# Moving r_new ahead of the rounded parts in the last Runge-Kutta stage, halving that stage's cubic, and two smaller reorderings

## The diff under test

In the last stage `r_new` comes ahead of the two `split_tanh`, with a wait of its own for the state of that stage; the cubic of the last stage is done in two halves as in the others; two pairs of GpSimd waits change places; the four `give_y` of a chunk go two and two to steps 1 and 2, at stages 1 and 2, where three went to step 1 (stages 1 to 3) and one to step 2 (stage 1).

```diff
@@ GpSimd
                 add(t["e0"], hd_of(step), r0, e0_ready)
+                pool.wait_ge(q_clipped, m)
                 pool.wait_ge(e0_ready, m)
-                pool.wait_ge(q_clipped, m)
                 add(t["base0"], q0_of(step), t["e0"], base_ready[0])
...
                     add(t["ru"], t["rz"], t["q1_v"], ru_ready)
+                    pool.wait_ge(ru_ready, m)
                     pool.wait_ge(q2_v_ready, m)
-                    pool.wait_ge(ru_ready, m)
                     add(t["rv"], t["ru"], t["q2_v"], rv_ready)
@@ VectorE
-            HALVED = (0, 1, 2)
-
-            def cubic(n, k, step, h, of):
-                if h == 0 or k not in HALVED:
+            def cubic(n, k, step, h):
+                if h == 0:
                     dve.wait_ge(sq_ready, n + 1)
                 if k == 0:
                     if h == 0:
                         dve.wait_ge(q_clipped, step + 1)
-                    ins = dve.scalar_tensor_tensor(of(a_ps), of(sq_ps), TOP_SQUARE if step else 3.0e38, of(q0_of(step)),
+                    ins = dve.scalar_tensor_tensor(half(a_ps, h), half(sq_ps, h), TOP_SQUARE if step else 3.0e38, half(q0_of(step), h),
                                                    ALU.min, ALU.mult)
                 else:
-                    ins = dve.scalar_tensor_tensor(of(a_ps), of(sq_ps), -LAST_EDGE if k == K - 1 else -3.0, of(q_at),
+                    ins = dve.scalar_tensor_tensor(half(a_ps, h), half(sq_ps, h), -LAST_EDGE if k == K - 1 else -3.0, half(q_at, h),
                                                    ALU.add, ALU.mult)
                 ins.then_inc(a_ready[h], 1)
...
                 for h in range(2):
-                    if k in HALVED and h == 0:
-                        dve.wait_ge(a_ready[0], len(HALVED) * step + HALVED.index(k) + 1)
-                    elif k in HALVED or h == 0:
-                        dve.wait_ge(a_ready[1], n + 1)
+                    dve.wait_ge(a_ready[h], n + 1)
...
-                    if c > 0 and s == 1 and k > 0:
-                        give_y(c - 1, k - 1)
-                    if c > 0 and s == 2 and k == 1:
-                        give_y(c - 1, J - 1)
+                    if c > 0 and s in (1, 2) and k in (1, 2):
+                        give_y(c - 1, 2 * (s - 1) + k - 1)
+                    if k == 3 and step + 1 < T:
+                        dve.wait_ge(q_ready[1], n + 1)
+                        dve.wait_ge(rv_ready, step + 1)
+                        with_q(r_new, R_GAIN[4], t["rv"], rn_ready)
                     split_tanh(n, 0)
                     split_tanh(n, 1)
                     if k == 0:
                         first_base(step)
-                    if k in HALVED:
-                        cubic(n, k, step, 0, lambda ap: half(ap, 0))
-                        cubic(n, k, step, 1, lambda ap: half(ap, 1))
-                    else:
-                        cubic(n, k, step, 1, lambda ap: ap)
-                    if k == 3 and step + 1 < T:
-                        dve.wait_ge(rv_ready, step + 1)
-                        with_q(r_new, R_GAIN[4], t["rv"], rn_ready)
+                    cubic(n, k, step, 0)
+                    cubic(n, k, step, 1)
                     prepare(n, k, step)
```

## The program it belongs to

```python
def _derivative(q, p, drive, coupling, bias):
    i_couple = jnp.tanh(q) @ coupling.T
    dq = q - q ** 3 / 3.0 - p + drive + i_couple + bias
    dp = EPSILON * (q + ALPHA - BETA * p)
    return (dq, dp)

def _rk4_step(q, p, drive, coupling, bias):
    dq1, dp1 = _derivative(q, p, drive, coupling, bias)
    dq2, dp2 = _derivative(q + 0.5 * DT * dq1, p + 0.5 * DT * dp1, drive, coupling, bias)
    dq3, dp3 = _derivative(q + 0.5 * DT * dq2, p + 0.5 * DT * dp2, drive, coupling, bias)
    dq4, dp4 = _derivative(q + DT * dq3, p + DT * dp3, drive, coupling, bias)
    q_next = q + DT / 6.0 * (dq1 + 2 * dq2 + 2 * dq3 + dq4)
    p_next = p + DT / 6.0 * (dp1 + 2 * dp2 + 2 * dp3 + dp4)
    return (jnp.clip(q_next, -CLAMP, CLAMP), jnp.clip(p_next, -CLAMP, CLAMP))

# scanned over t: q0 = p0 = cond, 128 drives x[:, t, :]; result x + trace of q
```

## The kernel as it stood

| | |
|---|---|
| time, median of 3 runs | 1543.12 us (1543.11 to 1543.35) |
| the profiled execution's own time | 1542.67 us |
| span in its trace | 1540.5 us |
| VectorE (DVE) busy | 1387.6 us, 90% |
| ScalarE (ACT) busy | 1194.4 us, 78% |
| TensorE (PE) busy | 1274.7 us, 83% |
| GpSimd (POOL) busy | 1166.2 us, 76% |
| chain that ended last | DVE 65%, ACT 24%, issue 10%, PE 1% |

### Profiler output for the unedited kernel

The page is one execution under the profiler, slowest core; times in us unless marked ns, Lnnn a source line. Parts: engine busy times, 40 slices in busy tenths (PEclk is TensorE's granted clock), DMA queues, the critical chain, the costliest instruction groups (busy, mean ns, idle before and its releaser), DMA issues.

```text
span 1540.5 us, 103478 instructions
## 1 busy us (share of the span) xinstructions
PE 1274.7 (83%) x37141; PEld 1135.3 (74%) x37141; DVE 1387.6 (90%) x12953; ACT 1194.4 (78%) x8073; POOL 1166.2 (76%) x3842
## 2 busy tenths in 40 slices
PE   5888888888888888888888888888888888888886
PEld 4777777777777777777777777777777777777776
DVE  6999999899999999999999989999889999999997
ACT  5778777777777777777787878777777777777776
POOL 3777777777777777777777777777777777777775
DMA  1000000000000000000000000000000000000000
GB/s 51 5 18 18 18 18 4 18 18 18 18 6 17 18 18 18 18 4 18 18 18 18 5 17 18 18 18 16 7 18 18 18 18 4 18 18 18 11 6 16
DMA packets 9788, 24.47 MB, mean 16 GB/s; under 512 B 548, under 2 KB 552, under 8 KB 9272
## 3 DMA queue, kind: packets, MB, share of 16 engines
q1 hardware_dynamic: 9272, 17.86, 4.5%
HBM read 9.47 MB, written 8.39 MB: 12 GB/s over the span
## 4 chain that ended last, share of the span: by engine, by line
DVE 65%; ACT 24%; issue 10%; PE 1%; DMA 0%; DVEq 0%; ACTq 0%; POOL 0%
ACT t_hilo L355 15%; DVE pre L552 15%; DVE t_hilo L520 14%; DVE rough L560 10%; DVE tf_ps L538 6%; DVE q_at L569 5%; ACT tf_ps L358 5%; DVE q_all L515 4%; DVE r_new L556 4%; DVE tf_ps L535 2%; DVE y_nat L578 2%; DVE base_up L526 1%; ACT hd L343 1%; DVE t_lo_top L520 1%; ACT q_v L350 1%
## 5 line engine op out<-in xcount | busy, mean ns | idle before, releaser
L262 PE MATMUL g_even_low_odd<-t_hilo,w_hi 128*128 128x16 f16 (+1 forms) x12288 | 801.8, 180 | 243.4 <-ACT t_hilo L355 239.9
L262 PEld LDWEIGHTS g_even_low_odd<-t_hilo,w_hi 128*128 128x128 f16 x12288 | 565.6, 105 | 380.1 <-ACT t_hilo L355 377.3
L262 PE MATMUL g_even_low_odd<-t_hilo,w_lo 128*128 128x16 f16 x8192 | 671.3, 174 | 1.6 <-issue 1.6
L355 ACT ACTIVATE t_hilo<-rough 128x32 f16<-128x32 f32 x2048 | 356.5, 221 | 322.4 <-DVE rough L560 280.2
L262 PE MATMUL g_ps<-t_hilo,w_lo 128*128 128x16 f16 x8192 | 478.8, 174 | 1.4 <-issue 1.3
L262 PEld LDWEIGHTS g_even_low_odd<-t_hilo,w_lo 128*128 128x128 f16 x8192 | 456.5, 104 | 1.1 <-issue 1.1
L520 DVE CUSTOM_DVE_ANT_1 t_hilo<-tf_ps,t_hilo 128x32 f16<-128x32 f32 x2048 | 312.3, 189 | 117.7 <-ACT tf_ps L358 117.5
L262 PE MATMUL g_ps<-t_hilo,w_hi 128*128 128x32 f16 x8192 | 411.2, 191 | 0.4
L262 PEld LDWEIGHTS g_ps<-t_hilo,w_lo 128*128 128x128 f16 x8192 | 377.0, 104 | 2.4 <-issue 2.1
L262 PEld LDWEIGHTS g_ps<-t_hilo,w_hi 128*128 128x128 f16 x8192 | 308.6, 107 | 1.4 <-DVE t_lo_top L520 0.7
L358 ACT ACTIVATE tf_ps<-q_at 128x32 f32<-128x32 f32 x2048 | 306.5, 180 | 1.6 <-DVE q_at L569 1.2
(11 more groups left out here) (77 smaller groups left out, 2269.8 us busy)
## 6 DMA issues: line engine op xcount, KB each, us to landing
x_nat<-in_x SPq DMA_DIRECT2D x32, 256.0 KB
out<-y_nat SPq DMA_DIRECT2D x32, 256.0 KB
c_nat<-in_L_cond_coupling SPq DMA_DIRECT2D x1, 1024.0 KB, 5.6
cond_nat<-in_cond SPq DMA_DIRECT2D x1, 32.0 KB, 5.4
bias_nat<-in_L_cond_bias SPq DMA_DIRECT2D x1, 2.0 KB
```

The source lines that it names most:

```text
L262: return pe.matmul(out, w[:, k, j * P:(j + 1) * P], rhs, start=first, stop=False, skip_group_check=True)
L355: act.activation(t_hi(n, h), half(rough, h), ACT.Tanh, scale=one_over_s).then_inc(th_ready[h], 1)
```

## Timing with the edit

New time over old: 1.0187, so slower.

The changed kernel took 1572.15 us (median of 4 runs, 1571.11 to 1572.58) against 1543.11 us for the kernel before (median of 4): a ratio of 1.0187, 95% interval 1.017 to 1.0205. It is slower by 29.0 us, or 0.114 us in each of 255 steps. The forecast was 1537 us. (The input has 256 drives, so there are 256 steps and 1024 stages, and not 128 and 512 as stated above; the 255 records of `r_new` are as stated.)

A forecast was written before the change was run, and what follows sets the result against it. VectorE was taken to bound the last stage: 0.05 us per step given back, about half eaten by late rounded parts, 0.025 us net, 6.4 us in all, giving 1537 us (1530 to 1546).

The forecast's parts named there:

- VectorE sets the pace in the last stage: Last stage: VectorE runs without a gap from the rounded parts to the stage's end, idling only ahead of them for ScalarE's tanh.
- the addend would follow the halved cubic: Last stage: addend 0.23 us after the cubic starts instead of 0.28 us, giving back 0.05 us per step, 12.8 us at most.
- the gap ahead of the rounded parts: VectorE's 0.17 us between the last q_at and the rounded parts; r_new there delays them 0.02 to 0.04 us.
- The handover from GpSimd's `rv` to VectorE: Last stage, ahead of r_new: estimated at 0.03 to 0.05 us after rv ends on GpSimd at 704.32.
- `r_new`'s slot: Last stage on VectorE: 0.13 us, just fitting the gap if r_new can start by 704.33.
- r_new reaches GpSimd earlier, where nothing critical waits: GpSimd's use of the earlier r_new: no critical work waits for it there, so the effect counts as zero.
- The spread outputs: The outputs move from one gap ahead of the rounded parts to another, counted as zero.
- the swapped waits: GpSimd: may bring rv a little earlier; no row prices that, so no size was given.
- The case named for the slower side: GpSimd handover of 0.10 us: rounded parts 0.09 us late, 0.04 us per step lost, about 1553 us; slower by over 0.2%: 0.15.

The follow-up runs named there:

- e0: Not a run: a tile of the kernel, which GpSimd adds to `q_all` in `base0` at the start of a step; it has no measured time.

## Review

### Why the prediction was wrong

The main cause: of all the change's edits, one swap of two GpSimd waits makes the loss, the one ahead of `base0`, GpSimd's sum of `q_all` and `e0` at the start of a step. Swapped alone in the old kernel, it took 1569.65 us, 26.7 us more than the 1542.95 us of the kernel before in the same session; put back alone in the changed kernel, it left 1544.08 us instead of 1572.15 us. With the old order `base0` started 0.15 us after the clip (the VectorE instruction that begins a step and writes `q_all`), within 0.01 us of VectorE's `base_up`, a sum of the same two tiles; with the new one 0.08 us after it, and so 0.06 us ahead of `base_up`. Both read two operands from SBUF. When `base0` starts ahead, it runs through and `base_up` stands; when it starts together with `base_up` or just behind it, `base0` is the one held: before, GpSimd's `base0` took 0.39 us instead of 0.32 us, off the path; after, VectorE's `base_up` took a slot (the time until the next instruction starts) of 0.26 us instead of 0.14 us, on the path that sets the kernel's time. 0.12 us x 255 is 30.6 us by the rows; 29.0 us were measured. With `base0` made to wait for `base_up`, the swap kept, the slot was 0.14 us again, so the overlap is what costs; that kernel took 1557.79 us, as the later `base0` made GpSimd late further on. That both read the same tiles is not needed for it: `r_new` on VectorE was held in the same way beside GpSimd's `base3`, and these two share no operand.

The Trainium skill states this rule in SBUF — State Buffer, section Who interferes with whom: a VectorE instruction with two SBUF inputs contends with a GpSimd instruction that reads SBUF, and "Issue order, not op shape, decides who blocks." The traces agree: 0.39 us on GpSimd one way, 0.26 us on VectorE the other way, with `base0` moved by only 0.06 us against `base_up`. The page also says that the pair of ports is held for the whole instruction; by the ends that the profile gives, the hold is shorter here. With `base3` cut short, `r_new` began at 713.84, 0.07 us before `base3`'s end in the profile (713.91), and still had a slot of 0.14 us, so it was no longer held, though the profile shows `base3` still running.

Point by point:

- That VectorE sets the pace in the last stage, and idles there only ahead of the rounded parts of the tanh, was right; the chain is 73% VectorE after.
- That the addend would follow the halved cubic after 0.23 us, where it was 0.28 us with `r_new` between them, was right: 0.22 us (711.76 to 711.98).
- That `r_new`, moved into the gap ahead of the rounded parts, would delay them by only 0.02 to 0.04 us was mis-sized: they start 0.25 us after the last `q_at` of stage 2 (711.29 to 711.54) instead of 0.17 us, 0.08 us late. The handover from GpSimd's `rv` to VectorE was put at 0.03 to 0.05 us; no run shows that between these two engines, and it is 0.10 us (711.26 to 711.36). The swap ahead of `rv` made up for it, since `rv` followed `ru` after 0.08 us instead of 0.15 us. And `r_new`'s slot, put at 0.13 us, was 0.18 us in most steps, because GpSimd's `base3` (711.21 to 711.53) had begun 0.15 us earlier. With `base3` cut to a quarter of its columns (which leaves out part of a linear term), and `base0`'s waits in their old order, the slot was 0.14 us and the kernel took 1538.69 us, 3.6 us less than the kernel before beside it. The 0.08 us were just won back behind the gap, so the last stage came out even, 1.48 us from that `q_at` to the clip before and after, where 0.025 us of gain were forecast.
- That "r_new reaches GpSimd earlier, where nothing critical waits" was right: with `base0`'s waits alone put back, `base0` kept its old place although `r_new` came early. The spread outputs seem to count zero as forecast: the steps that hold them take 5.97 us after (median), as those that hold none, but no run has them alone.
- The step that failed: the swapped waits were credited only with bringing `rv` a little earlier, and stood in the sum at nothing. That the other swap moves `base0` too, and what runs on VectorE in that moment, was not asked; it cost 26.7 of the 29.0 us. The case named for the slower side, a handover of 0.10 us from GpSimd to VectorE, is what was measured, but it did not make this loss: where the swap ahead of `rv` does not hide it, with both swaps left out of the changed kernel, the time was 1559.4 us, 16.5 us over the kernel before.

How to see it in a profile: the stall does not appear as idle time. VectorE's busy time rose instead, 32.4 us of it in `base_up`, and the view of waits has only 0.5 us ahead of it in all; the mean duration of this untouched instruction, 215 to 343 ns, gives it away.

What is not settled is why the order of two waits moves a start by 0.07 us. It was measured at two places, and the time it takes was in both removed by waiting first for the event that comes last; no run tells more.

### What to carry to other kernels

Before an off-path GpSimd instruction is moved, even by 0.07 us, look at what VectorE runs in that moment: if both read two SBUF operands, the one that starts second stands (so here in two pairs), and the one that stands should be the one off the path. Making the GpSimd operation wait for VectorE's is no free cure when GpSimd has little slack (here 0.23 us per step; the kernel took 13.7 us more than with the old order of the waits). After a change, compare the mean durations of instructions that it did not touch.

### What the runs showed of the hardware

- Order of two waits on GpSimd: with the event that comes last waited for first, the instruction began 0.08 us after that event (`base0` after the clip, `rv` after `ru`), with it last 0.14 to 0.15 us.
- An instruction of VectorE with one operand in PSUM was not held: the last stage's cubic began at 711.76 beside GpSimd's `r` (711.72 to 712.11), with 0.28 us for its two halves.
- A result of GpSimd reached VectorE 0.10 us after its profiled end (`rv` to `r_new`, 711.26 to 711.36, and 712.04 to 712.14 with both swaps left out). In the last of these, `q_at` had ended 0.13 us before, so it was `rv` that `r_new` waited for.
